# A convolution, a two-layer recurrence and a routed tree on eight cores: order of the tree weights' loads, of their splitting, and 128-row operands

### Which function is being tuned?

```python
w_eff = cos(phases) * w_real - sin(phases) * w_imag
h = conv1d(x, w_eff)                                  # 16 taps, 64 -> 64 channels
...
for layer in (0, 1):                                  # h_t = tanh(...), 256 states
    h_t = tanh(W_ih @ x_t + b_ih + b_hh + W_hh @ h_prev)
h = h + (states @ fc_w.T + fc_b)                      # the input was layer-normed
...
current = 0                                           # tree on layernorm(h), 255 nodes
for _ in range(8):
    score = sum(x * w1s[current]) + b1s[current]
    current = current * 2 + (sign(score) + 1) / 2 + 1
out = sum over the 8 nodes i of (x @ w2s[node_i] + b2s[node_i]) * gelu(abs(score_i))
h = h + out
```

### Which lines change?

The loads of the tree's weights (`w2_top`, `w2`) are issued after the convolution, each part after the one before it has landed, and the small copies of bias rows move from ScalarE's queue to SyncE's, ahead of them. One part of the weights is split before the turns instead of two; five parts are split in the turns 18 to 37, the high half of a piece between the two h_lo and the low half behind them; the high halves of the last two parts are made by ScalarE behind the recurrence and their low halves by VectorE in four pieces between the steps of the tree. The sorted rows are copied whole (`xq`, 128 rows), the lower scores are taken from them with `w_hi` and `w_lo`, `xs` is made from them beside that; top products and spreads have 128 rows, with two matmuls of top products instead of three. The fillers are moved and counted anew.

```diff
@@ -61,7 +61,8 @@
 POOL_SUMS = (0, 1, 2, 3, 4, 5, 7)
 DVE_SUMS = tuple(i for i in range(SLOT_TILES) if i not in POOL_SUMS)
 WQ = 8
-W2_BEFORE = 2
+W2_BEFORE = 1
+W2_LATE = 2
 W2_PIECES = 4
 WSCALE = 256.0
 WROWS = CH + 2
@@ -97,7 +98,7 @@
 MASK_ORDER = ("mwwmmmw", "mmwmmwmw")
 AWAKE_FIRST = 66
 AWAKE_X = 12
-AWAKE = [4, 2, 1, 5, 9, 0, 2]
+AWAKE = {"fc": 2, "middle": 3, "count": 3, "ends": 2, "ranks": 5, "scores": 6}
 SCORE_TILES = 5
 
 
...
@@ -170,7 +171,7 @@
 
         early = sb("early", [P, EARLY])
         w2_f = sb("w2_f", [P, GROUPS * SUB_PAIRS, CH])
-        w2t_f = sb("w2t_f", [CH, GROUPS * (TOP + 1), CH])
+        w2t_f = sb("w2t_f", [P, GROUPS * (TOP + 1), CH])
         used = [0]
 
         def early_words(*shape):
...
@@ -209,9 +210,8 @@
             return bias_k[:, B_AT[name]:B_AT[name] + B_SIZE[name]]
 
         ones_k = sb("ones_k", [P, P], F16)
-        w1_s = sb("w1_s", [P, ABOVE + GROUPS * PATH], F16)
         w2_p = sb("w2_p", [P, GROUPS * SUB_PAIRS, 2, CH], F16)
-        w2t_p = sb("w2t_p", [CH, GROUPS * (TOP + 1), 2, CH], F16)
+        w2t_p = sb("w2t_p", [P, GROUPS * (TOP + 1), 2, CH], F16)
         b2_f = sb("b2_f", [PATH, GROUPS, CH])
 
         ident_h = sb("ident_h", [P, P], F16)
...
@@ -265,8 +265,9 @@
         to_slot = halves_f16[:, 0:TILES * SLOTS].rearrange("p (t s) -> p t s", s=SLOTS)
         to_token = halves_f16[:, 0:SLOT_TILES * NTP].rearrange("p (i n) -> p i n", n=NTP)
         slots_b = sb("slots_b", [P, NTP], F16)
-        sel = sb("sel", [NBITS, COPIES, 2, CH], F16)
-        bitsT = sb("bitsT", [NBITS, SLOTS], F16)
+        sel = sb("sel", [P, COPIES, 2, CH], F16)
+        bitsT = sb("bitsT", [P, SLOTS], F16)
+        xq = sb("xq", [P, SLOTS], F16)
         xs = sb("xs", [P, 2, SLOTS], F16)
 
 
...
@@ -375,14 +376,25 @@
             for i, part in enumerate(weight_parts):
                 sp.dma_start(w_f32[:, part], weights[:, part]).then_inc(s_wload[i], 16)
 
-            sp.dma_start(w2t_f[:, :, :], w2_top).then_inc(s_w2load[0], 16)
-            for g, part in enumerate(w2_parts):
-                sp.dma_start(w2_f[:, part, :], w2[:, part, :]).then_inc(s_w2load[g], 16)
-            sp.dma_start(b2_f[:, :, :], b2).then_inc(s_b2load, 16)
+            sp.wait_ge(s_pool, N_POOL_EARLY)
+            sp.wait_ge(s_bias_lo, 1)
+            sp.wait_ge(s_whi_first, 1)
+            for half in range(2):
+                sp.dma_start(w_lo[CH + half:CH + half + 1, 0:H].rearrange("o (p j) -> o p j", p=P // 2),
+                             bp_layers[0:P // 2, half, :]).then_inc(s_rows, 16)
+                sp.dma_start(bias_k[half:half + 1, 0:2 * H].rearrange("o (p j) -> o p j", p=P),
+                             bp_layers[:, half, :]).then_inc(s_rows, 16)
             sp.wait_ge(s_bias_lo, 2)
             for half in range(2):
                 sp.dma_start(bias_k[half:half + 1, 2 * H:].rearrange("o (p j) -> o p j", p=REST_ROWS),
                              bp_rest[:, half, :]).then_inc(s_rest, 16)
+            sp.wait_ge(s_conv, 2)
+            for half in range(2):
+                sp.dma_start(w2t_f[half * CH:(half + 1) * CH, :, :], w2_top).then_inc(s_w2load[0], 16)
+            for g, part in enumerate(w2_parts):
+                sp.dma_start(w2_f[:, part, :], w2[:, part, :]).then_inc(s_w2load[g], 16)
+                sp.wait_ge(s_w2load[g], 16 if g else 48)
+            sp.dma_start(b2_f[:, :, :], b2).then_inc(s_b2load, 16)
 
             for half in range(2):
                 tiles = slice(half * TILES // 2, (half + 1) * TILES // 2)
...
@@ -445,6 +457,7 @@
             setup(pool.memset(ident_f[:, :], 0.0))
             setup(pool.affine_select(out=ident_f[:, :], in_=ident_f[:, :], compare_op=ALU.not_equal, fill=1.0,
                                      base=0, pattern=[[-1, P]], channel_multiplier=1))
+            pool.memset(bitsT[:, :], 0.0)
             setup(pool.memset(sel[:, :, :, :], 0.0))
 
             setup(pool.affine_select(out=sel[:, :, :, :], in_=sel[:, :, :, :], compare_op=ALU.not_equal, fill=1.0,
...
@@ -472,11 +485,6 @@
             setup(pool.memset(mask[:, :, 0:2], 1.0))
             assert done[0] == N_POOL_SETUP, done[0]
 
-
-            pool.wait_ge(s_wlo, len(weight_parts))
-            pool.tensor_copy(w1_s[0:CH, :], weight("w1", 0)[0:CH])
-            pool.tensor_copy(w1_s[CH:P, :], weight("w1", 1)[CH:P]).then_inc(s_w1s, 1)
-            pool.wait_ge(s_w1s, 1)
 
             for batch, rows in enumerate(ROWS):
                 pool.wait_ge(s_stat, 3 + batch)
...
@@ -599,47 +607,70 @@
                 to = step_columns(s)[1]
                 return v.tensor_tensor(h_lo[l][:, :, to:to + SEG], full, h_hi[l][:, :, to:to + SEG], ALU.subtract)
 
-            def lows(turn):
-                for l, n in ((0, turn), (1, turn - 1)):
-                    if ROUGH - 1 <= n < LAST:
-                        dve.wait_ge(s_hf[l], n - ROUGH + 2)
-                        low(l, n % STEPS, full_of(l, n)).then_inc(s_lo[l], 1)
+            def lows(l, n):
+                if ROUGH - 1 <= n < LAST:
+                    dve.wait_ge(s_hf[l], n - ROUGH + 2)
+                    low(l, n % STEPS, full_of(l, n)).then_inc(s_lo[l], 1)
 
 
             first_half, second_half = range(HALF), range(HALF, TILES)
             dve.wait_ge(s_hc, 1)
             statistics(1, first_half)
             centre(first_half)
-            rows_in_halves(1, first_half)
             dve.wait_ge(s_hc, 2)
             statistics(2, second_half)
+            rows_in_halves(1, first_half)
+            centre(second_half)
             columns_of_inputs(0)
-            centre(second_half)
             rows_in_halves(2, second_half)
             columns_of_inputs(1)
...
             for i in range(len(weight_parts)):
                 low_weights(i)
 
-            def split_w2(full, parts):
-                link(v.tensor_scalar(parts[:, :, 0, :], full, WSCALE, None, ALU.mult))
+            def high_w2(full, parts):
+                return v.tensor_scalar(parts[:, :, 0, :], full, WSCALE, None, ALU.mult)
+
+            def low_w2(full, parts):
                 return v.scalar_tensor_tensor(parts[:, :, 1, :], full, WSCALE, parts[:, :, 0, :], ALU.mult, ALU.subtract)
 
-            dve.wait_ge(s_w2load[0], 32)
-            split_w2(w2t_f[:, :, :], w2t_p).then_inc(s_w2p, 1)
+            dve.wait_ge(s_w2load[0], 48)
+            link(high_w2(w2t_f[:, :, :], w2t_p))
+            low_w2(w2t_f[:, :, :], w2t_p).then_inc(s_w2p, 1)
             for g in range(W2_BEFORE):
                 if g:
                     dve.wait_ge(s_w2load[g], 16)
-                split_w2(w2_f[:, w2_parts[g], :], w2_p[:, w2_parts[g], :, :]).then_inc(s_w2p, 1)
-
-            def piece_of_w2(nth):
-
-                g, piece = W2_BEFORE + nth // W2_PIECES, nth % W2_PIECES
+                link(high_w2(w2_f[:, w2_parts[g], :], w2_p[:, w2_parts[g], :, :]))
+                low_w2(w2_f[:, w2_parts[g], :], w2_p[:, w2_parts[g], :, :]).then_inc(s_w2p, 1)
+
+            def piece_of_w2(turn):
+
+                g, piece = W2_BEFORE + (turn - ROUGH) // W2_PIECES, (turn - ROUGH) % W2_PIECES
+                if turn < ROUGH or g >= WQ - W2_LATE:
+                    return None
                 first, pairs = w2_parts[g].start, w2_parts[g].stop - w2_parts[g].start
-                here = slice(first + pairs * piece // W2_PIECES, first + pairs * (piece + 1) // W2_PIECES)
-                if piece == 0:
-                    dve.wait_ge(s_w2load[g], 16)
-                last = split_w2(w2_f[:, here, :], w2_p[:, here, :, :])
-                if piece == W2_PIECES - 1:
+                return g, piece, slice(first + pairs * piece // W2_PIECES, first + pairs * (piece + 1) // W2_PIECES)
+
+            def high_piece(turn):
+                if piece_of_w2(turn):
+                    g, piece, here = piece_of_w2(turn)
+                    if piece == 0:
+                        dve.wait_ge(s_w2load[g], 16)
+                    link(high_w2(w2_f[:, here, :], w2_p[:, here, :, :]))
+
+            def low_piece(turn):
+                if piece_of_w2(turn):
+                    g, piece, here = piece_of_w2(turn)
+                    last = low_w2(w2_f[:, here, :], w2_p[:, here, :, :])
+                    if piece == W2_PIECES - 1:
+                        last.then_inc(s_w2p, 1)
+
+            def late_piece(nth):
+                g = WQ - W2_LATE + nth // 2
+                first, pairs = w2_parts[g].start, w2_parts[g].stop - w2_parts[g].start
+                here = slice(first + pairs * (nth % 2) // 2, first + pairs * (nth % 2 + 1) // 2)
+                dve.wait_ge(s_w2hi, nth // 2 + 1)
+                last = low_w2(w2_f[:, here, :], w2_p[:, here, :, :])
+                if nth % 2:
                     last.then_inc(s_w2p, 1)
 
             def wide(rows):
...
@@ -697,9 +728,10 @@
 
             dve.wait_ge(s_pool, N_POOL_STATES)
             for turn in range(FIRST, LAST + 1):
-                lows(turn)
```

(88 more changed lines are left out.)

### Where does the old version spend its time?

The page is one execution under the profiler, slowest core; times in us unless marked ns, Lnnn a source line. Parts: engine busy times, 40 slices in busy tenths (PEclk is TensorE's granted clock), DMA queues, the critical chain, the costliest instruction groups (busy, mean ns, idle before and its releaser), DMA issues.

```text
span 152.9 us, 5529 instructions; the slowest of 8 cores (146.2 to 152.9 us)
## 1 busy us (share of the span) xinstructions
PE 120.6 (79%) x2257; PEld 94.2 (62%) x2257; DVE 106.0 (69%) x285; ACT 57.0 (37%) x186; POOL 57.0 (37%) x122
## 2 busy tenths in 40 slices
PE   5939012599989899996774999998999999994960
PEld 5839001499888888895652555333676877882650
DVE  2690038399487887879884875997867986388570
ACT  3342311256656656564521145384344354000000
POOL 7143024998100000002121000300778999888800
PEclk9999955579999999999999598799999999999599
DMA  4859999300000000000000000000000000000001
GB/s 35 259 123 247 289 345 356 114 0 6 9 4 4 4 4 4 4 4 4 0 6 2 4 0 4 0 2 0 4 0 0 4 0 4 0 0 4 0 0 56
DMA packets 3698, 7.30 MB, mean 48 GB/s; under 512 B 1495, under 2 KB 1944, under 8 KB 3672
## 3 DMA queue, kind: packets, MB, share of 16 engines
q1 hardware_dynamic: 3224, 6.92, 15.7%
q10 hardware_dynamic: 448, 0.00, 0.2%
HBM read 6.72 MB, written 0.20 MB: 45 GB/s over the span
## 4 chain that ended last, share of the span: by engine, by line
PE 39%; DVE 19%; POOL 12%; DMA 11%; ACT 5%; issue 5%; SPq 5%; ACTq 1%; DVEq 0%; POOLq 0%
PE pairs L1075 32%; DMA bias_k<-bp_layers 6%; PE bank L1075 6%; DMA early<-weights_dram 5%; DVE h_lo L600 5%; POOL summed L512 4%; POOL summed L507 4%; DVE w_p L625 4%; ACT h_hi L979 3%; SPq L376 2%; DVE total L904 2%; DVE w_p L624 2%; ACT h_f L981 1%; POOL ys L517 1%; POOL summed L515 1%
## 5 line engine op out<-in xcount | busy, mean ns | idle before, releaser
L1075 PE MATMUL pairs<-h_hi,w_hi 128*128 128x49 f16 x492 | 34.5, 187 | 0.0
L979 ACT ACTIVATE h_hi<-pairs 128x98 f16<-128x98 f32 x82 | 19.9, 257 | 23.6 <-PE pairs L1075 23.2
L1075 PE MATMUL pairs<-w_p,w_f 128*128 x270 | 27.8, 258 | 0.0
L1075 PE MATMUL pairs<-h_lo,w_hi 128*128 128x49 f16 x324 | 23.2, 184 | 4.1 <-DVE h_lo L600 3.8
L1075 PEld LDWEIGHTS pairs<-h_hi,w_hi 128*128 128x128 f16 x492 | 26.0, 98 | 0.5
L1075 PE MATMUL pairs<-h_hi,w_lo 128*128 128x49 f16 x324 | 25.6, 183 | 0.0
L1075 PEld LDWEIGHTS pairs<-w_p,w_f 128*128 128x128 f16 x270 | 21.6, 101 | 5.6 <-issue 2.7
L1075 PEld LDWEIGHTS pairs<-h_lo,w_hi 128*128 128x128 f16 x324 | 17.8, 96 | 6.2 <-DVE h_lo L600 5.7
L1075 PEld LDWEIGHTS pairs<-h_hi,w_lo 128*128 128x128 f16 x324 | 18.4, 96 | 0.0
L600 DVE TENSOR_TENSOR h_lo<-h_f,h_hi 128x98 f16<-128x98 f32 x52 | 13.3, 261 | 6.9 <-ACT h_f L981 6.1
L483 POOL TENSOR_TENSOR rs<-rs,mhalf 128x2 f32<-128x2 f32 (+1 forms) x4 | 2.8, 708 | 39.1 <-DVE rs L668 39.1
(11 more groups left out here) (207 smaller groups left out, 246.4 us busy)
## 6 DMA issues: line engine op xcount, KB each, us to landing
w_f<-w_dram SPq DMA_DIRECT2D x4, 512.0 KB, 12.7
w_f<-w_dram SPq DMA_DIRECT2D x4, 480.0 KB, 11.5
early<-taps_dram SPq DMA_DIRECT2D x1, 512.0 KB, 5.2
early<-weights_dram SPq DMA_DIRECT2D x1, 512.0 KB, 7.9
early<-x_dram SPq DMA_DIRECT2D x1, 414.0 KB, 6.5
early<-weights_dram SPq DMA_DIRECT2D x1, 384.0 KB, 9.6
early<-x_dram SPq DMA_DIRECT2D x1, 311.0 KB, 6.9
early<-weights_dram SPq DMA_DIRECT2D x1, 195.5 KB, 8.3
```

Of the source, the lines that this page charges most:

```text
L979: a.activation(h_hi[l][:, :, to:to + SEG], z, ACT.Tanh, scale=1 / WSCALE).then_inc(hi_ready, 1)
L1075: return mm(z, w, x, start=start, stop=True, skip_group_check=True)
```

### What were the times without the change?

| what | before |
|---|---|
| time, median of 3 runs | 153.38 us (152.91 to 158.98) |
| profiled execution, its own time | 154.57 us |
| its span, slowest core (core 3) | 152.9 us |
| spans of the cores | 146.2 to 152.9 us |
| PE busy | 120.6 us (79%) |
| DVE busy | 106.0 us (69%) |
| ACT and POOL busy | 57.0 us each (37%) |
| DMA share and clock, 20.0 to 28.5 us | 0.94 and 0.50 |
| copy of the bias rows in the chain of waits | 8.81 us, from 19.53 |
| two turns of the recurrence in the chain of waits | 2.65 us |
| w_p in that chain: high half, low half | 0.23 us (0.21 and the start of the next), 0.42 us |
| filler before the ranks | 0.44 us |
| two fillers after a spread, 98.6 to 102.5 us | 0.54 us |
| POOL busy, 115.0 to 134.0 us | 16.68 of 19.00 us |

### What was expected?

It took the bias-row copy to bound the start, nearly full VectorE the turns and spreads, and GpSimd what follows. Start 5.3 + turns 2.4 + tree 1.7 = 9.4 us from 153.4, so 144.0 us, range 140.5 to 149.0.

### What happened to the run time?

Change in run time: -5.3%.

The changed kernel took 144.78 us (median of 4 runs, 144.56 to 146.02). Its ratio to the kernel before is 0.947 (95% interval 0.938 to 0.957), some 8.1 us of the 153.1 that the executions of before at 152.91 and 153.38 give. Executions in a slower state of the chip are left out of the comparisons: two of the four of before here (158.6 and 159.0 us), and in the experiments six of seven or five of six of before, one of four with the turn order alone, three of four with spreads of 20 rows and five of six (155.3 to 157.2 us) with the loads alone moved, so that the last is one execution against one of before.

A forecast was written before the change was run, and what follows sets the result against it.

The forecast's parts named there:

- the start: Before the recurrence: with tree weights behind the convolution, bias copies land by about 21, inputs near 23.3; 5.3 us saved.
- the turns: In the recurrence: high half moves into VectorE's gap, last pieces leave the loop; 0.12 us a turn, 2.4 over 20.
- the tree: After the recurrence: earlier scores and fewer fillers before the bits, before the ranks and among the spreads; 1.7 us saved.
- scores: In the tree: copies of 128 rows start the scores earlier, late pieces on VectorE take most back; 0.3 us saved.
- fewer fillers: In the tree, before the bits: fewer fillers, where nine ran for 3.80 us at a clock of 0.57; 0.6 us saved.
- one filler before the matmuls that rank the groups: In the tree, before the ranks: the one filler there goes; 0.4 us saved.
- fillers alone: In the tree, among the spreads: pairs of fillers go, though VectorE is busy 7.40 of 8.0 us; 0.4 us saved.
- The way to be slower: Serial weight loads miss their turns, stalling VectorE over 2 us for each of six parts: 12 us, 156 us; slower 0.03.

### Why was the prediction right?

The forecast was 144.0 us and a gain of 9.4; the changed kernel took 144.78, a gain of 8.1 (ratio 0.947). The main cause is the place of the tree weights' loads. With these loads alone moved behind the convolution in the kernel before, the recurrence on the odd cores began at 22.0 to 23.4 us instead of 28.1 to 29.1, and the time was 149.4 us instead of 153.1 (one execution each). With the changed kernel's loads alone put back right behind the other weights, the recurrence began at 29.3 to 32.3 us instead of 19.6 to 21.9, and the time was 152.5 us. The order within a turn is the second cause, 2.8 us of turns when changed alone. That the sum came so close is in part luck: between the slowest cores of the two traces the start gave 1.4 us more than counted, the turns 1.2 less and the tree 0.8 less, and the rough turns (those before the states have low halves), which the forecast left as they were, took 0.2 more.

- **The start, forecast at 5.3 us.** The forecast let the small copies of bias rows land early and ScalarE take the first rows at 17.7 instead of 20.20. Between the slowest cores it gave 6.7 (28.59 to 21.87). The mechanism was right and the term undersized: 17.7 was the time at which ScalarE had finished the weights in the trace of before, but the weights themselves landed earlier without the tree weights in the DMA engines. ScalarE began their second part at 14.95 instead of 16.23 and took the first rows at 16.33, and the hole in the convolution (idle time of TensorE in which nothing that the profile shows was missing) shrank from 4.9 to 0.7 us. The small copies landed in 1.8 and 2.0 us instead of 7 to 9 and no longer set the end. The inputs, forecast for 23.3, would by the 17.7 have been ready at 22.9; the 0.4 between has no row. They were ready at 21.82.
- **Queue or load.** Moving the small copies from ScalarE's queue to SyncE's is not the cause. On ScalarE's queue they took 6.9 to 8.6 us to land with the loads early and 1.8 to 3.9 with the loads alone moved. On SyncE's queue they took 11 to 12 us behind early loads, and 1.8 to 2.9 ahead of late ones. The Trainium skill, page "DMA: Bandwidth & Descriptors", section "Issuing engines are not separate DMA queues", says that transfers of all issuing engines run on the same 16 DMA engines, so that another issuer saves only issue time. The trace agrees that a queue of their own did not keep the copies from being slow beside the loads, though behind the loads on one queue they were slower by 4 us.
- **The turns, forecast at 2.4 us.** VectorE splits a piece of the tree weights in each turn. The forecast moved the high half of the piece (0.23 us) into a gap and counted half of it as gained, as VectorE was nearly full. The median core gave 2.4 (42.5 to 40.1), the slowest only 1.2. The mechanism was right: the new order alone, with as many pieces, brought the turns to 39.7. The bound was not: I took VectorE's sum of work for it, yet after the change VectorE waited 10.6 us in the turns for the full states that ScalarE writes (6.1 before), and TensorE's share rose from 0.92 to 0.94. What I did not see is that TensorE then shows holes in the turns, 0.2 to 1.6 us a core. With the loads put back ahead of them, all else as changed, the turns took 38.5 to 39.5 us. Part of the holes stands 5 to 7 us behind the last load, so what the loads beside the turns cost by themselves stays open.
- **The tree, forecast at 1.7 us; the step that failed.** It gave 1.1 at the median of the cores (0.5, 0.2 and 0.4 in three stages) and 0.9 between the slowest. Of the first stage I had counted 1.3: scores 0.3, fewer fillers (matmuls that nothing reads) before the bits 0.6, one filler before the matmuls that rank the groups 0.4. That last filler was not on the path: from the end of the group's last operation to the first rank matmul it was 0.45 us before (83.53 to 83.98) and 0.32 after (75.79 to 76.11), and the next wait behind it, for a late weight piece that ended at 76.87, took that back. From the copy of `packed` on VectorE to the last of the bits it was 8.9 us before (88.17 to 97.10) and 9.2 after (80.41 to 89.63): taking the scores from the whole copied rows (`xq`) bought nothing that the late pieces and the waits between them did not use. Only the bits' transposes gained, 0.05 us behind the bits instead of 0.59. What holds this stage at 15.7 us on every core, whatever its clock, was not tried.
- **The rows of the spreads, not in the forecast.** The spreads are the matmuls that copy the bits of the tokens' ways through the tree. I priced them by fillers alone, 0.4. With 20 rows instead of 128 in the changed kernel, the stretch up to the first weighing took 14.4 to 14.8 us on all cores instead of 11.2 to 13.5. Whether the fillers could have gone without the rows is answered by it: not without this cost.
- **The way to be slower**, loads that miss their turns, did not occur: each part of 480 or 512 KB landed in 4 us, a part lasted four turns, and VectorE waited for no load in the turns of any core.

### What carries over to other kernels?

Loads that are needed late do not only wait behind others, in these traces they held up everything that moved through the same DMA engines: earlier loads, copies of one KB (7 to 12 us instead of 2), and TensorE's own progress (3.2 to 4.9 us in the convolution). Place them behind the last transfer of the start and spread them out, then look for holes put down to "issue" where they went. In a loop, fill the wait of an engine with its side work instead of putting that work behind the wait. An earlier start is only worth what the next engine's program order lets through: with the loads alone moved, the rough turns gave back 1.7 us, since VectorE still split two parts ahead of them.

### What did the runs show of the hardware?

**Holes of TensorE end behind a late instruction packet.** A hole is idle time of TensorE in which nothing that the profile shows was missing. With full DMA engines in the convolution, every core of four kernels stood there for 2.3 to 5.9 us; with the loads late, every core of four others for 0 to 1.9. When the late loads ran all at once, the holes moved into the rough turns, 2.2 to 5.0 us a core. The page of the kernel before lists transfers of the kind "instruction" among the DMA queues, 20 packets of 16 KB on queue q8. The hole of 4.90 us on its core 3, from 15.01 to 19.91, holds one of them, which began at 17.49 and ended at 18.40; DMA queues from 15 to 20 us (packets, MB, share of the 16 engines):

```profile
q1 hardware_dynamic: 464, 1.51, 101.9%
q8 instruction: 1, 0.02, 1.1%
```

The traces of all eight kernels, eight cores each, have 116 such holes of over 0.15 us between the start of the convolution and the last transposes of rows. Every one of them ended 1.1 to 1.6 us after such a packet had ended. That TensorE waited for its instructions is inferred from this; no record names the wait. The Trainium skill, page "DMA: Bandwidth & Descriptors", section "Queues, rings and completion order", says that a DMA engine takes its queues in turn, a whole packet at a time. No run here shows a single packet's wait.

**The rows of an operand move the granted clock.** A pair of spreads, the matmuls between the bits and the first weighing, takes 0.48 us at full clock with 20 rows and with 128. But in the changed kernel with 20 rows, otherwise the same matmuls, the clock was 0.50 (1.2 instead of 2.4 GHz) on all eight cores from 3 to 12 us after the bits. In the traces with 20 rows and the old fillers (the kernel before, that with the loads alone moved, that with the turn order alone), three of 24 cores took 19.5 us instead of 12.4 to 12.8. On these three the clock fell 2.2 to 2.4 us after the bits and stayed at 0.50 for 17 us; on the others it had fallen before the bits and was back 1.7 us after them at the latest. Core 6 of the kernel with the new turn order alone, in windows:

```profile
94.00:98.00 4.00, 4.00 (x16) 0.95 (x15) 3.18 (x5) 1.62 (x2) 0.00 (x0) 0.50 0.00 0
98.00:102.00 4.00, 4.00 (x26) 2.03 (x24) 1.82 (x8) 0.81 (x1) 0.00 (x0) 0.50 0.00 0
102.00:106.00 4.00, 3.97 (x15) 1.10 (x13) 2.00 (x7) 1.77 (x3) 0.69 (x4) 0.50 0.00 0
```

PE is busy all the time here, with fillers of 128 rows between the spreads, and the clock does not come back. With 128 rows in the spreads the clock fell too, on most cores, but for 6.8 us at most, and no core of four traced kernels (32 cores) took over 13.6 us. Why the rows matter is not shown. The Trainium skill, page "TensorE: Matmul & The Clock Gate", Part 1, says that the gate's setting follows how busy TensorE has been of late. These windows show a PE that the profile calls busy throughout at half clock, so here the measurement, with the operands' rows in it, decides.
